# Cross-attention and quantised feed-forward: stores awaited one stage later, one identity, and the first chunk cut into column pieces

### What does this kernel compute?

```python
x = x + attention(layernorm(x), ctx, ctx)            # 8 x 1024 rows of 512, 16 heads, causal mask
n = layernorm(x)
h = gelu(quantize_a16(n) @ quantize_w8(W_in) + b_in)  # 512 -> 2048
x = x + quantize_a16(h) @ quantize_w8(W_out) + b_out  # 2048 -> 512

def quantize_a16(x):                                  # one scale for the whole tensor
    amax = jnp.clip(jnp.max(jnp.abs(x)), 1e-08, None)
    scale = 32767.0 / amax
    return jnp.clip(jnp.round(x * scale), -32768.0, 32767.0) / scale
```

### What does the change do?

Merge no longer waits for its last stores; SyncE waits for them in expand, ahead of its second load. The tiles that these stores read, and the semaphores, live until expand has ended. Merge itself loads chunk 0 for expand. The identity that project loads is kept, and neither expand nor contract loads it or waits for its biases ahead of the maximum. In expand chunk 0 is rounded and split in four pieces of 512 columns, and TensorE waits for each piece on its own. In contract the first piece is handled in four columns, low parts wait for single high parts, and TensorE waits for each column of every piece.

```diff
+class Back:
+
+
+    def __init__(self, nc, ctx):
+        m = Space(nc, ctx, "back")
+        self.x, self.xT = m.sb("x", [P, 4 * CT, D]), m.sb("xT", [P, 2, KD, CH])
+        self.raw = m.sb("raw", [P, 2, KD, CH])
+        self.s_xs, self.s_xts, self.s_raw = m.sems("x1_stored", 4), m.sems("xT_stored", 2), m.sems("raw_in", 2)
...
-        xs = m.sb("x", [P, NT, D])
+        xs, xT, s_xs, s_xts = back.x, back.xT, back.s_xs, back.s_xts
-        xT = m.sb("xT", [P, 2, KD, CH])
...
+            sync.wait_ge(s_xts[0], 2 * 16)
+            sync.dma_start(back.raw[:, 0, :, :], xnT_s[0:P, :, :]).then_inc(back.s_raw[0], 16)
...
-            for s_stored in s_xs:
-                act.wait_ge(s_stored, TURNS * 16 + 16)
-            for s_stored in s_xts:
-                act.wait_ge(s_stored, NCH // 2 * 16 + 16)
...
-def expand(nc, s_mark, s_pe0, s_top, b_in, ident_in, win16, win_high, xnT_s, xn_max, h_s, h_max):
+def expand(nc, s_mark, s_pe0, s_top, back, ident, b_in, win16, win_high, xnT_s, xn_max, h_s, h_max):
...
-            for dst, src in ((ident, ident_in), (bias, b_in)):
-                sync.dma_start(dst[:, :], src).then_inc(s_k0, 16)
+            sync.dma_start(bias[:, :], b_in).then_inc(s_k0, 16)
+            for s_stored in back.s_xts:
+                sync.wait_ge(s_stored, NCH // 2 * 16 + 16)
+            for s_stored in back.s_xs:
+                sync.wait_ge(s_stored, NCH // 4 * 16 + 16)
 
             def load(n, c):
-                sync.wait_ge(s_lo, n + 1)
+                sync.wait_ge(s_lo, n * KD + KD)
                 sync.sem_inc(s_mark, 1)
                 sync.dma_start(raw[:, c, :, :], xnT_s[bass.ds(n % NCH * P, P), :, :]).then_inc(s_x[c], 16)
 
-            load(0, 0)
...
-            pool.sem_inc(s_lo, 2)
+            pool.sem_inc(s_lo, 2 * KD)
 
             def second_part(n, c):
                 pool.wait_ge(s_acc, n * FT + FT)
-                pool.wait_ge(s_hi, n + 1)
-                pool.tensor_tensor(lo[:, c, :, :], raw[:, c, :, :], hi[:, c, :, :], ALU.subtract).then_inc(s_lo, 1)
-
-            second_part(0, 0)
+                pool.wait_ge(s_hi, n * KD + KD)
+                pool.tensor_tensor(lo[:, c, :, :], raw[:, c, :, :], hi[:, c, :, :], ALU.subtract).then_inc(s_lo, KD)
+
+            for k in range(KD):
+                pool.wait_ge(s_hi, k + 1)
+                pool.tensor_tensor(lo[:, 0, k, :], raw[:, 0, k, :], hi[:, 0, k, :], ALU.subtract).then_inc(s_lo, 1)
             with pool.Fori(0, NCH // 2) as i:
                 second_part(i * 2 + 1, 1)
                 second_part(i * 2 + 2, 0)
...
-            dve.wait_ge(s_k0, 2 * 16)
             spread_max(dve, "dve", xn_max[:, :], 1, tops, acc[:, 0, :], ident, ones, s_pe0, s_top, NCH + 4)
             link(dve.tensor_scalar(scale_x[:, 0:1], acc[:, 0, P:P + 1], 1e-8, None, ALU.max))
             link(dve.reciprocal(scale_x[:, 1:2], scale_x[:, 0:1]))
             link(dve.tensor_scalar(scale_x[:, 2:3], scale_x[:, 1:2], 32767.0, None, ALU.mult))
+
+            def integers(n, c):
+
+                x = raw[:, c, :, :]
+                dve.tensor_scalar(x, x, scale_x[:, 2:3], 32767.0, ALU.mult, ALU.min).then_inc(s_int, KD)
+                dve.wait_ge(s_int, n * (3 * KD) + KD)
+                dve.tensor_scalar(x, x, -32768.0, ROUND, ALU.max, ALU.add).then_inc(s_int, KD)
+                dve.wait_ge(s_int, n * (3 * KD) + 2 * KD)
+                dve.tensor_scalar(x, x, ROUND, None, ALU.subtract).then_inc(s_int, KD)
+
+            dve.wait_ge(s_x[0], 16)
+            for k in range(KD):
+                x = raw[:, 0, k, :]
+                dve.tensor_scalar(x, x, scale_x[:, 2:3], 32767.0, ALU.mult, ALU.min).then_inc(s_int, 1)
+                dve.wait_ge(s_int, k * 3 + 1)
+                dve.tensor_scalar(x, x, -32768.0, ROUND, ALU.max, ALU.add).then_inc(s_int, 1)
+                dve.wait_ge(s_int, k * 3 + 2)
+                dve.tensor_scalar(x, x, ROUND, None, ALU.subtract).then_inc(s_int, 1)
             dve.tensor_scalar(alpha[:, :], win_high[:, :], scale_x[:, 0:1], 1 / (127.0 * 32767.0), ALU.mult, ALU.mult).then_inc(s_scale, 1)
-
-            def integers(n, c):
-
-                x = raw[:, c, :, :]
-                dve.tensor_scalar(x, x, scale_x[:, 2:3], 32767.0, ALU.mult, ALU.min).then_inc(s_int, 1)
-                dve.wait_ge(s_int, n * 3 + 1)
-                dve.tensor_scalar(x, x, -32768.0, ROUND, ALU.max, ALU.add).then_inc(s_int, 1)
-                dve.wait_ge(s_int, n * 3 + 2)
-                dve.tensor_scalar(x, x, ROUND, None, ALU.subtract).then_inc(s_int, 1)
-
-            dve.wait_ge(s_x[0], 16)
-            integers(0, 0)
             with dve.Fori(0, NCH // 2) as i:
                 for p in range(NP):
                     if p in (1, 5):
...
             def first_part(n, c):
                 act.wait_ge(s_acc, n * FT + FT)
-                act.wait_ge(s_int, n * 3 + 3)
-                act.activation(hi[:, c, :, :], raw[:, c, :, :], ACT.Copy).then_inc(s_hi, 1)
-
-            first_part(0, 0)
+                act.wait_ge(s_int, n * (3 * KD) + 3 * KD)
+                act.activation(hi[:, c, :, :], raw[:, c, :, :], ACT.Copy).then_inc(s_hi, KD)
+
+            for k in range(KD):
+                act.wait_ge(s_int, k * 3 + 3)
+                act.activation(hi[:, 0, k, :], raw[:, 0, k, :], ACT.Copy).then_inc(s_hi, 1)
             act.wait_ge(s_scale, 2)
+            act.wait_ge(s_k0, 16)
             with act.Fori(0, NCH // 2) as i:
                 for o in range(2 * FT):
                     f, p = o % FT, o // HP
...
-            pe.wait_ge(s_k0, 2 * 16)
             pe.wait_ge(s_scale, 1)
             spread_max(pe, "pe", xn_max[:, :], 1, tops, acc[:, 0, :], ident, ones, s_pe0, s_top, NCH + 4)
             pe.wait_ge(s_chain, 1)
             with pe.Fori(0, NCH // 2) as i:
                 for o in range(2 * FT):
                     c, f = o // FT, o % FT
-                    if f == 0:
-                        pe.wait_ge(s_lo, i * 2 + c + 3)
                     pe.wait_ge(s_g, i * (2 * FT) + o + 1)
                     for k in range(KD):
+                        if f == 0:
+                            pe.wait_ge(s_lo, i * (2 * KD) + (c * KD + 2 * KD + k + 1))
                         for part in (hi, lo):
                             last = pe.matmul(acc[:, o % 8, :], win16[:, k, f * P:(f + 1) * P], part[:, c, k, :],
                                              start=(k == 0 and part is hi), stop=(k == KD - 1 and part is lo))
                     last.then_inc(s_acc, 1)
 
 
...
-            for dst, src in ((ident, ident_in), (bias, b_out)):
-                sync.dma_start(dst[:, :], src).then_inc(s_c, 16)
...
             load(0, 0)
+            sync.dma_start(bias[:, :], b_out).then_inc(s_c, 16)
...
             def low_parts(i, c, p):
                 piece, slot = i * SLOTS + (c * NP + p), c * NP + p
-                dve.wait_ge(s_hi, piece * HP + HP)
                 dve.wait_ge(s_mm, piece + 1)
                 for f in range(HP):
-                    ins = dve.scalar_tensor_tensor(lo[:, p, f, :], h[:, slot, f, :], rel[:, p * HP + f:p * HP + f + 1],
-                                                   hi[:, p, f, :], ALU.mult, ALU.subtract)
-                ins.then_inc(s_lo, 1)
+                    dve.wait_ge(s_hi, piece * HP + (f + 1))
+                    dve.scalar_tensor_tensor(lo[:, p, f, :], h[:, slot, f, :], rel[:, p * HP + f:p * HP + f + 1],
+                                                   hi[:, p, f, :], ALU.mult, ALU.subtract).then_inc(s_lo, 1)
 
...
-            dve.wait_ge(s_c, 2 * 16)
-            rounded(0, 0, 0)
-            for p in range(2):
-                step(0, 0, p)
+            dve.wait_ge(s_h[0], 16)
+            for f in range(HP):
+                v = h[:, 0, f, :]
+                dve.tensor_scalar(v, v, sc[:, 3:4], ROUND, ALU.mult, ALU.add).then_inc(s_round, 1)
+            for f in range(HP):
+                if f == 2:
+                    rounded(0, 0, 1)
+                dve.wait_ge(s_hi, f + 1)
+                dve.scalar_tensor_tensor(lo[:, 0, f, :], h[:, 0, f, :], rel[:, f:f + 1], hi[:, 0, f, :], ALU.mult, ALU.subtract).then_inc(s_lo, 1)
+            step(0, 0, 1)
+            dve.wait_ge(s_c, 16)
...
-            for p in range(2):
-                high_parts(0, 0, p)
+            for f in range(HP):
+                v = h[:, 0, f, :]
+                act.wait_ge(s_round, f + 1)
+                act.activation(v, v, ACT.Copy, bias=-ROUND).then_inc(s_int, 1)
+                act.wait_ge(s_int, f + 1)
+                act.activation(hi[:, 0, f, :], v, ACT.Identity, scale=rel[:, f:f + 1]).then_inc(s_hi, 1)
+            high_parts(0, 0, 1)
...
-            pe.wait_ge(s_c, 2 * 16)
...
-                        pe.wait_ge(s_lo, i * SLOTS + (c * NP + p) + (SLOTS + 1))
                         for f in range(HP):
+                            pe.wait_ge(s_lo, i * (SLOTS * HP) + ((c * NP + p) * HP + SLOTS * HP + f + 1))
...
+        ident = m.sb("ident", [P, P])
...
```

(61 more changed lines are left out.)

### Where does the old version spend its time?

How to read it: one execution, slowest core, us unless ns; L and a number is a source line. 1 busy time by engine, 2 the same in 40 slices (tenths; PEclk the granted TensorE clock), 3 DMA queues, 4 the chain that set the end, 5 groups by cost and what they waited for, 6 DMA issues and landing times. The chain is left out here.

```text
span 3578.8 us, 54827 instructions
## 1 busy us (share of the span) xinstructions
PE 3402.0 (95%) x19242; PEld 1384.1 (39%) x19242; DVE 2510.4 (70%) x4050; ACT 2150.2 (60%) x2525; POOL 1656.2 (46%) x810
## 2 busy tenths in 40 slices
PE   6999996999999999999999999969869999799999
PEld 3444442233333333333333333324434444344444
DVE  7777774777777777777777777718754444467775
ACT  3444442577777777777777777646645555566664
POOL 0000001587887887887887887766641111100000
PEclk8999997899999999999999999989989999899999
DMA  5444544232332322322323323127854544566553
GB/s 198 162 173 165 178 149 118 67 88 67 89 83 71 91 77 76 91 71 82 91 66 87 89 64 92 47 91 281 291 193 195 199 188 176 234 245 241 233 211 117
DMA packets 218326, 494.60 MB, mean 138 GB/s; under 512 B 46306, under 2 KB 80226, under 8 KB 191338
## 3 DMA queue, kind: packets, MB, share of 16 engines
q1 hardware_dynamic: 205088, 441.92, 37.4%
q10 hardware_dynamic: 13056, 50.33, 3.5%
HBM read 255.18 MB, written 186.67 MB: 123 GB/s over the span
## 5 line engine op out<-in xcount | busy, mean ns | idle before, releaser
L896 DVE TENSOR_REDUCE p_half_max<-p_scores 128x1 f32<-128x512 f32 x2048 | 1287.1, 685 | 376.1 <-PE p_scores L1017 361.3
L862 POOL TENSOR_TENSOR p_pair_sum<-p_probT 128x1024 f32<-128x1024 f32 x512 | 1205.5, 2363 | 348.0 <-ACT p_probT L983 347.7
L983 ACT ACTIVATE p_probT<-p_scoresT 128x1024 f32<-128x1024 f32 x1024 | 1008.1, 1024 | 321.8 <-PE p_scoresT L1039 215.8
L1017 PE MATMUL p_scores<-p_kq 96*128 96x512 f16 x2048 | 700.2, 387 | 22.2 <-DMA p_kq<-p_hi_lo 22.0
L1036 PE MATMUL p_scoresT<-p_kq 106*128 106x512 f16 x2048 | 640.9, 379 | 5.4 <-ACT p_probT L983 5.3
L1045 PE MATMUL p_acc<-p_probT,p_v 128*32 128x512 f32 x4112 | 506.7, 599 | 0.0
L1017 PEld LDWEIGHTS p_scores<-p_kq 96*128 96x128 f16 x2048 | 190.4, 97 | 595.9 <-DVE p_half_max L896 342.4
L1453 PE MATMUL p_acc<-p_hi,all_win 128*128 128x512 f16 x1024 | 389.8, 381 | 12.6 <-POOL p_lo L1358 12.6
L1453 PE MATMUL p_acc<-p_lo,all_win 128*128 128x512 f16 x1024 | 389.6, 380 | 0.0
L1404 DVE TENSOR_REDUCE p_high<-p_g 128x1 f32<-128x2048 f32 x64 | 146.3, 2286 | 247.0 <-ACT p_g L1435 247.0
L1435 ACT ACTIVATE p_g<-p_acc,p_b_in,p_alpha 128x512 f32<-128x512 f32 x256 | 194.0, 778 | 173.9 <-PE p_acc L1453 173.8
(11 more groups left out here) (187 smaller groups left out, 4302.4 us busy)
## 6 DMA issues: line engine op xcount, KB each, us to landing
h_s<-p_g SPq DMA_DIRECT2D x64, 1024.0 KB, 3.9
p_h<-h_s SPq DMA_DIRECT2D x64, 1024.0 KB, 8.2
p_kq<-p_hi_lo SPq DMA_DIRECT2D x384, 128.0 KB, 2.4
p_x<-x SPq DMA_DIRECT2D x33, 1024.0 KB, 8.9
p_oT<-oT_s SPq DMA_DIRECT2D x36, 512.0 KB, 4.6
p_raw<-xnT_s SPq DMA_DIRECT2D x17, 1024.0 KB, 6.6
p_recip<-recip_s SPq DMA_DIRECT2D x65, 256.0 KB
p_ctx<-ctxT SPq DMA_DIRECT2D x16, 1024.0 KB, 6.9
```

Source lines behind the costliest of these rows:

```text
L862: pool.tensor_tensor(pair_sum[:, p, j:j + 2, :], probT[:, p % 2, j:j + 2, 0, :], probT[:, p % 2, j:j + 2, 1, :], ALU.add).then_inc(s_pre, 2)
L896: dve.tensor_reduce(half_max[:, par, j * 4 + n // 2, n % 2:n % 2 + 1], scores[:, u % 3, :], axis=AX.X, op=ALU.max, negate=True).then_inc(s ...
L983: act.activation(probT[:, p % 2, j, :, :], scoresT[:, j % 2, :, :], ACT.Exp).then_inc(s_exp, 1)
L1017: pe.matmul(scores[:, u % 3, :], kq[par][0:QK, 1, j, (blk % 2 * 4 + qt) * P:(blk % 2 * 4 + qt + 1) * P], kq[par][0:QK, 0, j, half * CH:(ha ...
```

### How fast was the old version?

| what | before |
|---|---|
| median of 3 runs | 3581.16 us |
| profiled execution, its own time | 3580.61 us |
| its span | 3578.8 us |
| TensorE busy | 3402.0 us (95%) |
| VectorE, ScalarE, GpSimd busy | 2510.4, 2150.2, 1656.2 us |
| merge's end to expand's first product (2640 to 2662 us): TensorE busy, granted clock | 0.95 of 22 us, 0.50 |
| rest of expand (2662 to 3124 us) | 445.85 of 462 us, 0.98 |
| most of contract (3146 to 3579 us) | 425.66 of 433 us, 1.00 |

### What happened to the run time?

The edit hardly moved the run time (-0.49%).

The changed kernel takes 3563.94 us (median of 6 runs, 3560.66 to 3564.28) beside 3581.14 us before (median of 6 runs, 3579.16 to 3582.08): 17.2 us less, a ratio of 0.9951 with a 95% interval of 0.9938 to 0.9964. The profiled execution took 3564.28 us, its span is 3562.5 us; TensorE is busy for 3401.8 us of it, as before (3402.0).

What follows compares the result with a forecast made beforehand. The prediction took latency before TensorE's first product in expand and contract as the bound: 3581.2 - 13.8 (merge to expand) - 7.3 (expand to contract) = 3560.1 us, within 3555.5 to 3566.0.

Steps and rivals of the forecast that it cites:

- TensorE idles between the stages and is busy in the loops, so an earlier first product moves the end as much.: Between stages: latency bounds; an earlier first product moves the kernel's end equally, provided TensorE's pace in the loops stays.
- Without the stores' wait and the load of the identity the maximum starts 6.0 us earlier.: Merge to expand: the maximum's first step comes at 2641.9 us instead of 2647.9, 6.0 us less.
- The other pieces follow at GpSimd's 1.15 us, so the first accumulation ends 13.8 us sooner.: Expand's chunk 0: pieces after the first follow every 1.15 us; first accumulation ends at 2651.7 us instead of 2665.5.
- a risk of 1 to 3 us from the two beside each other: Smaller risk: GpSimd slowed by VectorE beside it, taking 1 to 3 us of the gain; no chance of its own.
- Some is paid back, as TensorE works in gaps at its lower clock.: Start of expand: part of the gain is lost to TensorE's lower clock; no separate size, 13.8 us together.
- The maximum of contract starts 2.6 us earlier, and then h is awaited.: Expand to contract: maximum starts at 3113.1 us instead of 3115.7; first piece of h lands at an estimated 3117.4.
- One column takes 2.5 us to the first product; together 7.3 us.: Contract's start: after one column's rounding and splitting, first product at 3119.9 us instead of 3127.2, 7.3 us less.
- If the finer waits held the loop up by half a microsecond a piece, 3592 us.: Contract's loop, strongest opposing case: 64 pieces lose 32 us in all, 3592 us; doubted, slower by over 0.2% given 0.03.

### Why the forecast of 3560.1 us came out 3.8 us low

The main cause of the measured 17.2 us is latency taken off in front of TensorE's first product in two stages. From merge's last store to expand's last maximum the kernel takes 456.7 us instead of 467.5 (10.7 less), from there to contract's first product 12.6 instead of 19.4 (6.7 less), and contract's loop is as long as before (444.7 and 444.5 us). With contract alone put back as it was, the kernel took 3569.6 us and that second stretch 19.4 us again, while the first stayed at 456.7.

- **"TensorE idles between the stages and is busy in the loops, so an earlier first product moves the end as much."** Half right. It held for contract. In expand the first product came 15.2 us earlier (21.7 to 6.6 us after merge's last store), but it was followed by gaps, so the first gelu, which marks the end of the first accumulation, came 11.2 us earlier and the stage ended 10.7 us earlier. The forecast took the end of the first accumulation rather than its start, and that was the right mark. Of the 11.2 us, 6.5 lie ahead of the maximum. Another 1.5 lie between it and the first rounding, which had waited 1.25 us for the load of chunk 0 and stood behind one more small step of VectorE. The remaining 3.2 are what the first gelu lost when the chunk was rounded whole again.
- **"Without the stores' wait and the load of the identity the maximum starts 6.0 us earlier."** It starts 1.0 us after merge's last store instead of 7.5, 6.5 less. But the two waits don't add: with the stores awaited again it was 5.9 us, with the identity and bias awaited again 5.8 us. Either one alone costs 4.8 to 4.9 us of the 6.5, because a small load issued right behind the stores came in only with them: it was 4.65 us from the bias's issue to the maximum behind the stores, against 1.92 us before the change, where the stores had landed. At expand's end either one cost 5.7 to 5.9 us, as TensorE also ran 4 to 5 more products at the lower clock. The Trainium skill says in "DMA: Bandwidth & Descriptors", Queues, rings and completion order, that a completion's increment lands only after every earlier write of that DMA engine, across its queues. The 4.65 us agree with it, but they would also come from small loads whose data queue up behind the stores'; the trace doesn't part the two.
- **"The other pieces follow at GpSimd's 1.15 us, so the first accumulation ends 13.8 us sooner."** This is the step that failed. They follow every 2.17 us. VectorE's third rounding, 0.43 us alone, takes 1.28 while GpSimd subtracts (1.15 us, as forecast), so VectorE, ScalarE and GpSimd run one after the other for each piece, and three steps of 1.02 us too much are 3.1 us. With GpSimd held back until all roundings were done, each of them took 0.43 to 0.49 us, and the kernel 3560.9 us. The forecast had a risk of 1 to 3 us from the two beside each other, but took GpSimd for the one that is slowed. The Trainium skill has the rule in "SBUF — State Buffer", Who interferes with whom: VectorE in its 2-port modes, which tensor_scalar can enter, and GpSimd exclude each other on a shared pair of ports, and whichever issues second is blocked for the whole of the other's instruction. By that rule a rounding issued during a subtraction ends shortly after it, and the trace agrees (0.28 us after, in each of the three pieces).
- **"Some is paid back, as TensorE works in gaps at its lower clock."** Right, but no size was given; it was 0.5 us (2.8 us at the lower clock behind the first gelu instead of 1.9, half of it lost). The clock rose from 1.2 to 2.4 GHz after 15 products with the pieces (13 before), after 7 with the whole chunk and after 7 with GpSimd held back. With the first chunk rounded whole the first gelu came 3.2 us later than with pieces but expand's end only 1.8 us, and the kernel took 3564.2 us, no more than can be told from the 3563.9 us with pieces.
- **"The maximum of contract starts 2.6 us earlier, and then h is awaited."** Right: 7.9 to 5.3 us after expand's last maximum. Only 0.8 us of it reached the first rounding, since the first piece of h came in 9.9 us after that mark, 0.3 us later than assumed. With the identity and bias loaded and awaited again the first rounding came 0.8 us later.
- **"One column takes 2.5 us to the first product; together 7.3 us."** It took 2.74 us, and the start of contract gave 6.7. With the first piece whole but the waits for single columns kept it was 4.98 us, against 8.66 before: the finer waits are worth 3.7 us and the cut 2.2 at that point (with 0.8 for the earlier first rounding that is the 6.7), though the kernel then took 3564.0 us, no more than with the cut.
- **"If the finer waits held the loop up by half a microsecond a piece, 3592 us."** They don't: the loop took 444.7 us instead of 444.5, and the 0.2 us are the clock, which rose 5.0 us after contract's first product instead of 4.6.

The sum was 21.1 us; measured from merge's last store to the last product it is 17.25 us. Of the missing 3.9 us, 3.1 lie between merge and expand's end (13.8 forecast, 10.7 measured: 3.1 lost to the slower pieces and 0.5 to the clock, 0.5 won at the maximum), 0.6 at the start of contract and 0.2 in its loop. What stays open: how much merge's early load of expand's first chunk gives by itself, what putting back both waits at once would cost, and why merge's last store is issued anywhere from 2636.4 to 2642.2 us in eight profiles. An experiment without the early load was not made. An estimate from the kernel before, where the first rounding came 5.1 us after that load was issued: issued at expand's start it would be in at 2647.3 us at the earliest (2642.14 + 5.1), 2.7 us after the first rounding begins now.

### What carries over to other kernels?

Cut the first tile of a stage into pieces only after writing down which engines then run at once: here VectorE's roundings and GpSimd's subtractions took turns, four pieces at 2.17 us each gained 7.3 us at the first product but only 1.8 at the end of the stage, and holding GpSimd back until VectorE had finished brought the same first gelu with shorter gaps for TensorE. When two waits for DMAs stand side by side at the start of a stage, take both away or expect little; either one left here kept 4.8 us or more of the 6.5 they cost together. Judge an earlier start by when work becomes continuous, not by the first instruction. Before two kernels that differ by a microsecond are compared, take half of the time that TensorE spent at the lower clock off each.

### What did the runs show of the hardware?

- An instruction of VectorE that is held up by GpSimd is not shown as idle but as longer: 0.43 us became 1.28 us three times, each ending 0.28 us after GpSimd's subtraction, with no releaser named. A group's mean would hide it; it shows where single instructions of one line differ threefold.
- Behind stores of 1 MB still under way, small loads (the identity and a bias) took 4.65 us from issue of the last to the instruction that awaited them, against 1.92 us with nothing ahead.
- How long TensorE stays at 1.2 GHz at the start of dense work differs between nearly equal programs. In contract, from the first product to the rise, it was 5.0 us in the changed kernel, 2.6 us with the stores awaited in merge, 3.5 us with expand's first chunk whole and 3.6 us with GpSimd held back, though these four have the same code in contract. The stretches from first to last product (444.65, 443.49, 443.90 and 443.95 us) differ by half of it. In expand, three kernels with the same code up to there (the changed one, the one with contract put back and the one with contract's first piece whole) all ran 15 products at 1.2 GHz. The Trainium skill says in "TensorE: Matmul & The Clock Gate", Part 1: The HAM clock gate, that the number of products at the lower clock varies from run to run of one kernel; these are single profiles of several kernels, so contract's agree without showing it for one kernel, and expand's three don't show it. A difference of 1 us between two kernels that idle in the same places can be this alone.
